# The second query half's heads and the last experts in one program, eight units of 256 tokens

### What does this kernel compute?

```python
C = (qk + k_hop) * D                      # D = exp(decay), causal
Cn = C / (normalizer + EPS)
h = Cn @ vh                               # then a norm per head
x = _layernorm(x + hn)                    # x5, the tokens
scores = sigmoid(x @ gate_W) * route_scale
gate_full = ...                           # the two largest of 8, normalised
y = gelu(x @ W1 + b1) @ W2 + b2           # all 8 experts, hidden 128
x = _layernorm(x + sum(gate_full * y) + gelu(x @ Ws1 + bs1) @ Ws2 + bs2)
```

### Which lines change?

The two programs become one. The finished tokens of a pair q stay on chip, in eight tiles over the query tiles, and are the eight units of the expert part: a unit is one query half of two batch entries. The value products of tiles 8 to 15 are issued inside units 0 to 3, 64 instructions after the fifth expert of each; the scaling of the scores by the decay is done in halves beside the first four experts of a unit; the norms follow in the units after. ScalarE's exponentials and logarithms stand together after the fifth Gelu of a unit. The hidden product has two PSUM banks in place of three. The weights are loaded in three pieces. The functions of the expert part not shown in the diff (turning, logits, gating, norm) keep their bodies.

```diff
--- before.py
+++ after.py
...
-        rest = [work[:, 2 * VA + 512 * i:2 * VA + 512 * (i + 1)].rearrange("p (b d) -> p b d", b=2) for i in range(6)]
-        x4, x5, y, tmp = rest[0:2], rest[2:4], rest[4], rest[5]
+        rest = [work[:, 2 * VA + 512 * i:2 * VA + 512 * (i + 1)].rearrange("p (b d) -> p b d", b=2) for i in range(4)]
+        x4, y, tmp = rest[0:2], rest[2], rest[3]
+        x5 = [xqs[1 - q // 4][:, 2 * (q % 4):2 * (q % 4) + 2].rearrange("p b k v -> p b (k v)") for q in range(2 * B // 2)]
...
+        xT, acc, out = two(rT[0], (KT, S)), two(rT[1], (QT, D)), two(rows[2], (QT, D))
+        gate = two(rows[0], (QT, P))
+        gT = [part(rows[0], 512 + i * S, (QT, P)) for i in range(2)]
+        h = [part(rows[1], i * S, (1, S))[:, 0] for i in range(3)]
...
+        ph = [banks[:, 2 + i, 0:S] for i in range(2)]
+        fo = [banks[:, 4 + i].rearrange("p (q d) -> p q d", q=QT) for i in range(2)]
...
+            def load_weights():
+
+                sp.wait_ge(s_prod, G)
+                for tile, source in ((gw, dram["gate1"]), (b1, dram["f_b1"]), (rscale, dram["rscale"]),
+                                     (iota8m, dram["iota8m"]), (b2, dram["f_b2"]), (bs2, dram["rows"][:, R_BS2])):
+                    sp.dma_start(tile, source).then_inc(s_small, 16)
+                for i, (lo, hi) in enumerate(CHUNKS):
+                    sp.dma_start(w1[:, :, lo:hi], dram["f_w1"][:, :, lo:hi]).then_inc(s_weights[i], 16)
...
+            load_weights()
             load_max(12)
             load_max(13)
-            sp.wait_ge(s_prod, G)
-            load_experts(sp)
+            load_values(6)
             load_max(14)
             load_max(15)
-            for q in (6, 7):
-                load_values(q)
-                load_x4(q)
-                store(q - 2)
-            store(6)
-            store(7)
+            load_values(7)
+            load_x4(6)
+            send(0)
+            load_x4(7)
+            for f in range(1, UNITS):
+                send(f)
             for i in range(2):
-                sp.wait_ge(s_sent[i], 16 * 4)
+                sp.wait_ge(s_sent[i], 16 * UNITS // 2)
...
-            for u in range(B + 4, 2 * B):
-                args(u)
+            pool.wait_ge(s_turned, G)
+            for i in range(2):
+                pool.memset(gate[i], 0.0).then_inc(s_zero, 1)
+            token_bias(0)
+            args(12)
+            args(13)
+            token_bias(1)
+            args(14)
+            args(15)
+            token_bias(2)
             bias(6)
+            token_bias(3)
             bias(7)
+            for f in range(4, UNITS):
+                token_bias(f)
...
-            for u in range(B, 2 * B):
-                values(u)
...
+            def hidden(f, i):
+
+                weights_of(f, i)
+                if f > 0 or i > 1:
+                    pe.wait_ge(s_gelu, f * FN + i - 1)
+                for k in range(KT):
+                    ins = pe.matmul(ph[(f * FN + i) % 2], w1[:, k, ORDER[i]], xT[f % 2][:, k], start=(k == 0), stop=(k == KT - 1))
+                ins.then_inc(s_h, 1)
+
+            def outer(f, i):
+                pe.wait_ge(s_gelu, f * FN + i + 1)
+                if f > 0 or i > 1:
+                    pe.wait_ge(s_acc, f * FN + i - 1)
+                elif i == 0:
+                    pe.wait_ge(s_sc, G)
+                else:
+                    pe.wait_ge(s_kh, G)
+                for qt in range(QT):
+                    if i == 0:
+                        pe.matmul(fo[f % 2][:, qt], gT[f % 2][:, qt], b2, start=True, stop=False)
+                    ins = pe.matmul(fo[(f + i) % 2][:, qt], h[i % 3][:, qt * P:(qt + 1) * P], w2[:, ORDER[i]],
+                                    start=(i != 0), stop=True)
+                ins.then_inc(s_o, 1)
+
+            turn_tokens(0)
+            logits(0)
+            hidden(0, 0)
+            hidden(0, 1)
+            turn_gates(0)
+            for f in range(UNITS):
+                for i in range(FN):
+                    if i == 5 and f < 4:
+                        values(B + 2 * f)
+                        values(B + 2 * f + 1)
+                    if i + 2 < FN:
+                        hidden(f, i + 2)
+                    elif f + 1 < UNITS:
+                        hidden(f + 1, i + 2 - FN)
+                    if i == 0:
+                        pe.wait_ge(s_gT_copied, f + 1)
+                    outer(f, i)
+                    if f + 1 < UNITS:
+                        if i == 0:
+                            turn_tokens(f + 1)
+                        elif i == 2:
+                            logits(f + 1)
+                        elif i == 8:
+                            turn_gates(f + 1)
...
+                if q == 0:
+                    act.wait_ge(s_refill, 16)
+                    act.wait_ge(s_qk, SLABS + HALVES)
+                elif q == 4:
+                    act.wait_ge(s_mul, B)
                 for bb in range(2):
-                    ins = act.activation(x5[q % 2][:, bb], y[:, bb], ACT.Identity, bias=nb[:, bb:bb + 1],
+                    ins = act.activation(x5[q][:, bb], y[:, bb], ACT.Identity, bias=nb[:, bb:bb + 1],
                                          scale=rstd[:, bb:bb + 1])
                 ins.then_inc(s_x5, 1)
...
+            tokens_of(0)
+            gate_exps(0)
             exps(10)
             exps(11)
...
+            for f in range(UNITS):
+                for i in range(FN):
+                    act.wait_ge(s_h, f * FN + i + 1)
+                    if f > 0 or i > 2:
+                        act.wait_ge(s_o, f * FN + i - 2)
+                    act.activation(h[i % 3], ph[(f * FN + i) % 2], ACT.Gelu, bias=b1[:, ORDER[i]:ORDER[i] + 1]).then_inc(s_gelu, 1)
+                    if i == 0:
+                        act.wait_ge(s_gT, f + 1)
+                        act.copy(gT[f % 2], pgT).then_inc(s_gT_copied, 1)
+                    if i == 2 and f + 1 < UNITS:
+                        tokens_of(f + 1)
+                    if i == 4:
+                        if 1 <= f <= 4:
+                            roots8(f + 3)
+                        if f + 1 < UNITS:
+                            gate_exps(f + 1)
+                        if f > 0:
+                            last_roots(f - 1)
+                        if 2 <= f <= 5:
+                            roots(f + 2)
+                        if f in (1, 2):
+                            exps(10 + 2 * f)
+                            exps(11 + 2 * f)
+                    if i == 6 and 2 <= f <= 5:
+                        finish(f + 2)
+                    if i == 8 and f < 4:
+                        squares(f + 4)
+            last_roots(UNITS - 1)
...
+            def scaled_part(u, m):
+
+                dve.wait_ge(s_kh, G)
+                dve.wait_ge(s_exp, u + 1)
+                scores = kh[1].rearrange("p m (h b) v -> p b m h v", b=B)[:, u % B, m]
+                ins = dve.tensor_tensor(scores, scores, decay(u)[:, m], ALU.mult)
+                if m == 1:
+                    ins.then_inc(s_mul, 1)
...
+            dve.wait_ge(s_small, 16 * 6)
+            dve.wait_ge(s_zero, 2)
+            dve.wait_ge(s_prod, G)
+            dve.wait_ge(s_turned, G)
+            for step in range(4):
+                gating(0, step)
+            for f in range(UNITS):
+                for i in range(FN):
+                    dve.wait_ge(s_o, f * FN + i + 1)
...
+                    if f > 0 and i in (0, 1, 8):
+                        norm(f - 1, min(i, 2))
+                    if f < 4 and i < 4:
+                        scaled_part(B + 2 * f + i // 2, i % 2)
+                    if 1 <= f <= 4 and i == 4:
+                        weighted(f + 3)
+                    if f + 1 < UNITS and 4 <= i <= 7:
+                        gating(f + 1, i - 4)
+                    if 2 <= f <= 5 and i == 5:
+                        shifted(f + 2)
+                    if 1 <= f <= 4 and i == 7:
+                        added(f + 3)
+                    if f < 4 and i == 8:
+                        variance(f + 4)
+            for step in range(3):
+                norm(UNITS - 1, step)
...
-                cross_attention(nc, dram, centred, qblk, xqs, work, s_xq, s_ctx, aT, eT, experts.load)
-            experts_top2(nc, dram, experts)
+                cross_attention_and_experts(nc, dram, centred, store, qblk, xqs, work, s_xq, s_ctx, aT, eT)
```

### What did one profiled run look like?

The page is one execution under the profiler, slowest core; times in us unless marked ns, Lnnn a source line. Parts: engine busy times, 40 slices in busy tenths (PEclk is TensorE's granted clock), DMA queues, the critical chain, the costliest instruction groups (busy, mean ns, idle before and its releaser), DMA issues. The chain is left out here.

```text
span 1345.6 us, 25619 instructions
## 1 busy us (share of the span) xinstructions
PE 1092.3 (81%) x9470; PEld 861.5 (64%) x9490; DVE 650.0 (48%) x1422; ACT 541.7 (40%) x1018; POOL 525.0 (39%) x603
## 2 busy tenths in 40 slices
PE   6889999999988727989980778719989967689996
PEld 4665666666655416878870666518778857678885
DVE  3346666656654330311106333356677657546665
ACT  1345455555543302323320222225555542336665
POOL 6766766766777710000004640031522259100000
PEclk8899999999998758999995899959999975589998
DMA  5567667667544529989854551256689873100000
GB/s 173 196 221 273 225 215 259 227 214 276 181 148 150 192 78 355 320 329 320 313 179 125 186 175 63 80 171 208 202 303 294 264 236 133 55 25 24 32 23 24
DMA packets 110437, 251.23 MB, mean 187 GB/s; under 512 B 16784, under 2 KB 61152, under 8 KB 104064
## 3 DMA queue, kind: packets, MB, share of 16 engines
q1 hardware_dynamic: 81648, 160.64, 35.0%
q0 software_dynamic: 28688, 89.20, 19.2%
HBM read 174.14 MB, written 75.63 MB: 186 GB/s over the span
## 5 line engine op out<-in xcount | busy, mean ns | idle before, releaser
L1075 POOL DMA_INDIRECT r_buf<-in_rpe,r_cur x288 | 280.5, 974 | 124.8 <-issue 68.4
L779 DVE TENSOR_REDUCE a_nm<-a_sc 128x4 f32<-128x1024 f32 (+2 forms) x106 | 121.7, 1148 | 126.7 <-PE a_sc L500 125.1
L645 ACT ACTIVATE a_pT<-a_tr 128x1024 f32<-128x1024 f32 (+1 forms) x106 | 102.3, 965 | 131.3 <-PE a_tr L502 129.2
L500 PE MATMUL a_sc<-a_km,a_qm 32*128 32x256 f32 (+2 forms) x968 | 120.3, 373 | 4.1 <-DVE a_nm L779 4.1
L502 PE MATMUL a_tr<-a_qm,a_km 32*128 32x256 f32 (+2 forms) x968 | 118.1, 368 | 2.9 <-ACT a_pT L645 2.9
L500 PEld LDWEIGHTS a_sc<-a_km,a_qm 32*128 32x128 f32 x968 | 78.4, 192 | 42.0 <-issue 34.9
L1281 ACT ACTIVATE e_h<-e_ph,e_b 128x128 f32<-128x128 f32 x184 | 52.6, 368 | 129.9 <-PE e_ph L1240 129.9
L1240 PEld LDWEIGHTS e_ph<-e_xsT,e_w 128*128 128x128 f32 x736 | 88.7, 198 | 2.8 <-DVE e_xsT L1295 1.7
L1240 PE MATMUL e_ph<-e_xsT,e_w 128*128 128x128 f32 x736 | 89.2, 281 | 1.0 <-DVE e_xsT L1295 1.0
L1204 POOL DMA_DIRECT2D ys<-e_ys x23 | 12.5, 543 | 189.0 <-DVE e_ys L1302 189.0
L1251 PE MATMUL e_po<-e_w,e_h 128*128 128x256 f32 x368 | 84.2, 383 | 0.0
(11 more groups left out here) (324 smaller groups left out, 2115.9 us busy)
## 6 DMA issues: line engine op xcount, KB each, us to landing
e_w<-in_w SPq DMA_DIRECT2D x46, 1024.0 KB, 6.9
pos_rows<-r_buf POOLq DMA_DIRECT2D x72, 512.0 KB
x_rows<-pos_rows SPq DMA_DIRECT2D x72, 512.0 KB, 4.5
xs_by_expert<-a_zeros SPq DMA_DIRECT2D x32, 608.0 KB
r_buf<-in_rpe,r_cur POOLq DMA_INDIRECT x288
work<-centred SPq DMA_DIRECT2D x8, 528.0 KB, 6.0
xq<-runmax SPq DMA_DIRECT2D x8, 512.0 KB, 6.5
x_kh<-runmax SPq DMA_DIRECT2D x8, 512.0 KB, 6.1
```

The lines of the kernel that those rows point to most:

```text
L500: last_s = pe.matmul(out, lhsT, rhs, start=(s[0] == L1), stop=True, skip_group_check=True)
L645: act.activation(pT[n % 4][:, :, 0:width], bank_of("t", at)[:, :, 0:width], ACT.Exp).then_inc(s_exp, 1)
L779: dve.tensor_reduce(dst, src, AX.X, ALU.max, negate=True).then_inc(s_max, 1)
L1075: pool.indirect_dma_start(out=self.buf[i][:, j, :], out_offset=None, in_=self.dram["rpe"], in_offset=bass.IndirectOffsetOnAxis(ap=self.cur ...
```

### How long did it take before?

| | us |
|---|---|
| median of three runs | 1346.96 |
| profiled execution | 1347.32 |
| its span | 1345.6 |

### Faster or slower?

Slower: a run takes 1.6% more time than it did.

The changed kernel takes 1371.10 us (median of four runs, 1355.43 to 1373.95) against 1346.66 us for the kernel before: ratio 1.0158, 95% interval 1.0103 to 1.0213. It is slower, where 17 us less was forecast. The profiled execution took 1373.95 us, with a span of 1371.3 us.

A forecast was written before the change was run, and what follows sets the result against it. The kernel's end was held bound by second-half value products at TensorE's lower clock, an idle stretch, then the experts holding TensorE. Sum: 1347 - 70 + 30 + 12 + 8 + 12 = 1339, taken as 1330 for overlap, between 1308 and 1346.

The forecast's parts named there:

- The first outer product 70 us earlier, at about 1119: Start of the experts: with scaling moved behind the gating, the first outer product comes at about 1119, 70 us earlier.
- Value products for 30 us, and 12 us for a clock that may drop: Four mixed units: eight groups of 32 products at full clock, 30 us; runs of 64 may drop it, about 3 each.
- Table loads two a detour, 8 us in the later units: Later units: two hidden banks leave ScalarE's loads, 1.28 us each, two a detour, less covered; 2 us each, 8 in all.
- VectorE's unevenness, 12 us: Four units of about 25 us: VectorE gets some 10 us more in each, unevenly, taken as 3 us each.
- ScalarE in the first four units: Units 0 to 3: the sum has no term for ScalarE here; its table-load term is for the later units.
- Some of these stalls overlap, so 1330 and not 1339: Whole sum: 1339 if all of it comes; some of the stalls overlap, so 1330 is taken.
- The other side: First two mixed units: clock stays at half, 25 us more each, end at about 1380; slower given 0.09.

### Why was the prediction wrong?

The main cause: TensorE's clock falls to the half in and around the value products that the first four units (passes of 256 tokens through the nine experts) took in, and ScalarE loads a table for nearly every logarithm and exponential of a unit. The earlier start brought 64.8 us. Against it the value products took 30 at their price at the full clock, the half clock 25.6 more, added waits in these units 15.4, and the later units, with the end, 19.5, nearly all for the loads: 25.7 us longer in all. With one table load ahead of each unit's logarithms and exponentials and the value products split into four short runs the kernel takes 1326.6 us, against 1371.1 as changed and 1346.7 before. With the single load alone it is 1353.0, since the long run of value products hides the loads of the first four units and only the later ones gain. With the short runs alone it is 1361.6, not clear of the noise: the loads come out from behind the run, and TensorE waited 10.2 us for the Gelu behind them. Not all that the two edits give is the clock: with the single load and short runs placed one expert later, the first four units took 27.9 us less than with the single load alone, 18.0 of them busy time of TensorE and 9.9 waits.

- **The first outer product 70 us earlier, at about 1119: nearly right.** It came at 1124.3 in the profiled execution, 64.8 us earlier, behind GpSimd's decay chain, its memset of the gate tiles and VectorE's gating, the path that the prediction named. The profiles of the experiments have it between 1118.7 and 1122.5.
- **Value products for 30 us, and 12 us for a clock that may drop: the direction right, and the term for the clock mis-sized.** The four runs of 64 products took 9.1, 12.6, 12.4 and 13.8 us, 48.0 in all, 18 over their price at the full clock, and other matmuls, most of them right behind the runs, lose 7.6 more, a hidden group taking 2.05 us in place of 1.03. That is 25.6 us where 12 were set. With the value products in four short runs alone, the same matmuls kept TensorE busy for 25.8 us in one unit and for 38.1 in another, at mean clocks of 0.97 and 0.67: 12 us for a unit, where 3 were set. The Trainium skill ("TensorE: Matmul & The Clock Gate", "What's actually happening") says that a monitor sets the clock by how busy TensorE has been lately. The trace agrees that it falls behind idle stretches (behind one of 6.52 us the next four hidden matmuls took 2.07 us), but shows it fall with TensorE busy for 2.00 of 2.00 us by the profile too, so busy time in a profile does not tell the clock.
- **Table loads two a detour, 8 us in the later units: this step failed.** Two a detour means one load for all functions that stand together and one for the Gelu. The trace before already showed otherwise: in the norm of a batch the logarithm and the exponential next to it had a load each, so that detour had three loads and not two. The trace after has seven in unit 4, one ahead of each logarithm and exponential but one, and one for the Gelu, 10.7 us, and TensorE waited 17.7 us in units 4 to 7. These units and the end lost 19.5 us in place of 8. One load placed by hand ahead of a unit's logarithms and exponentials took them from 101.1 to 83.7 us; the kernel before needed 81.6. The Trainium skill ("ScalarE: Activation LUTs", "Table sets: the hidden batching unit") has one load serve a logarithm and then an exponential, by the set that holds both; here that held only where the set was named by hand. For a load the Trainium skill ("ScalarE: Activation LUTs", "What ACT_TABLE_LOAD costs") gives about 1283 ns, and this trace shows 1.28 us.
- **VectorE's unevenness, 12 us: near, as a wait.** TensorE waited 8.5 us for VectorE to empty the value banks. With the scaling done for one head of eight, VectorE had 13.3 us less work in these units, and the time was 1365.6, 5.5 us less and not clear of the noise, so VectorE's work is not what bounds these units.
- **ScalarE in the first four units: put at nothing.** TensorE waited another 7.4 us there for Gelus behind ScalarE's steps of the second half's norms. With the single table load this wait stayed at 7.4, and with the short runs beside it, in the one profile of that kernel, it was gone.
- **Some of these stalls overlap, so 1330 and not 1339: this step failed.** The losses came in full, and more. The waits and the slow runs went together: in units 1 to 3 TensorE waited 1.9 to 3.3 us for VectorE ahead of the value products, and the run then took 12.4 to 13.8 us, where unit 0, without a wait, took 9.1. That the wait brings the fall on holds for some cases only: in unit 0 the clock fell without one.

The sum as it came, by the spans: 64.8 us gained at the start, where 70 were forecast; 71.0 lost in the first four units, where 54 were forecast; 19.5 lost in the rest, where 8 were forecast; and nothing of the 9 that were taken off for overlap. The other side had been seen in the right place, a clock at half in the mixed units with an end near 1380, but at a chance of 0.09; the clock fell in all four of these units, though in none for the whole of it.

### What carries over to other kernels?

Putting functions of one table set side by side on ScalarE is not yet one load: read the loads in the trace, and name the set that holds them all where they count. Work that ran at the half clock where it stood should be priced at the half clock where it is moved to, until a trace shows otherwise, the more so if TensorE waits ahead of it: the 256 value products here took 48.0 us, between 30 at the full clock and 55 at the half (13.8 us for 64 of them). Two costs of which one hides the other have to be taken away together: here one table load for each group alone gave 18 us, short runs of value products alone 10, and both 44.5.

### What was not expected of the hardware?

Units with the same instructions on TensorE come out very differently in one execution, depending on whether the clock falls in them and for how long. With one table load for each group and short runs of value products, two units took 29.0 and 43.0 us at mean clocks of 0.94 and 0.64, in an execution of 1346.87 us where the other three took 1313 to 1328. In the slower of these units the clock, once fallen, stayed at the half through all four short runs and the expert matmuls between them; behind the one long run of the changed kernel it was back within some 3 us. So short runs alone do not keep the clock up.

The time spreads, and goes with the mean clock: the changed kernel took 1355.4 us once at a mean clock of 0.896, and 1368.5 to 1374.0 at 0.885 to 0.888. The kernel before took 1345.5 to 1347.8 us in the four executions beside it, and in the 19 beside the experiments it spread too, from 1334.6 at 0.894 to 1357.4 at 0.879. One profile of such a kernel is not enough to read a difference of a per cent.
